# An attention step with coefficient rows fetched by DMA, a split of 1,792 and 256 columns, and near probabilities accumulated on TensorE

## The chip, the cores and the metric

The kernel runs on one core of one Trainium2 chip. The metric is device time in microseconds of one launch. Engines are named as in the profile: PE is TensorE, DVE is VectorE, ACT is ScalarE, POOL is GpSimd, SP is SyncE, whose queue issues the transfers.

## The reference

The input is two waveforms of 327,680 samples, cut into frames of 80, so that there are 2 x 4,096 tokens. The model is one block of three parts:

- a tokenizer: a projection to 256 features, LayerNorm, GELU;
- attention with 16 heads of 16 features, in which queries serve as keys too, and the score of two tokens is multiplied by 62, or by 63 where both fall into the same of 64 hash buckets;
- a feed-forward part with eight low-rank experts, of which each token takes two.

The attention, which is what the change touches:

```python
proj = jnp.einsum('bshe,en->bshn', qa, hyperplanes)
buckets = jnp.einsum('bshn,n->bsh', (proj >= 0).astype(jnp.int32), 2 ** jnp.arange(NH))
scores = jnp.einsum('bhsd,bhtd->bhst', q, q) / jnp.sqrt(jnp.float32(E))
same = (b_hs[:, :, :, None] == b_hs[:, :, None, :]).astype(scores.dtype)
attn = jax.nn.softmax(scores * (NB - 2 + same), axis=-1)
out = jnp.einsum('bhst,bhtd->bhsd', attn, v)
```

## The kernel before

The launch has three stages: the tokenizer and the projections in 16 groups of 512 tokens, then the attention, then the experts in 16 groups again. The attention takes most of the span.

**The attention loop.** There are 32 heads (2 sequences of 16 heads), taken two at a time, in 16 passes of a hardware loop. The body of the loop is unrolled into 128 steps. A step is one tile of 128 keys against one half (2,048) of the queries of one head. The loop order in a head is half, then key tile, so that 32 steps in a row accumulate into one PSUM bank `acc[half]`.

**A step.** The 2,048 query columns of a step are dealt with in two ways. For the first 1,536 (`MULT`), PE makes the scores (`scores`, L718: two matmuls of 512 columns into `x_pair`, one into `x_single`), DVE multiplies them by 62 or 63 into SBUF (`scale`, L1048, once for 1,024 columns and once for 512), and ACT takes the exponential (L608). The factors are made by DVE for each step (`coefficient`, L1027) by comparing bucket numbers. For the last 512 (`EXPD`), PE makes two sets of scores (`masked_scores`, L730: a far one L735 and a near one L736), in which the pairs that don't belong are pushed to a very low value; ACT takes one exponential of both (L606), and POOL adds the near half to the far half (L528), since one of the two is zero everywhere.

**Values.** Then PE multiplies by the values (`values`, L738, L746): keys on the contraction axis, 16 features, a column of ones and padding as 32 stationary columns, and the 2,048 probabilities as the moving operand in four matmuls of 512 columns, float32. Each of the four goes to a column group of its own of the array (`tile_position=(0, 32 * j)`), and writes its own 32 partitions of `acc[half]`.

**Order on PE.** In step n PE issues `scores(n + 2)`, `values(n)`, `masked_scores(n + 2)`. `work` has four slots. The rows that shift the scores of a next head are prepared by POOL in 28 pieces of 256 columns on 64 partitions (`piece`, L498 to L511), one piece per step from step 20 of a head on, and DVE makes the one-hot rows of a next head in one go behind step 12 (`onehot`, L1003 to L1008). At the end of 32 tiles ACT copies `acc` (L600), PE turns it in four transposes (L754), DVE divides (L1032, L1038), and POOL adds the result to `hidden` (L519).

## Time and profile before

| | before |
|---|---|
| time, median of 3 runs | 6007.96 us (6002.07 to 6010.64) |
| profiled execution, its span from first to last instruction | 6016.2 us |
| mean granted TensorE clock | 0.940 of full |
| busy: DVE | 5478.6 us (91%) |
| busy: PE | 5328.8 us (89%) |
| busy: ACT | 4931.4 us (82%) |
| busy: POOL | 3597.2 us (60%) |
| moved by DMA | 143.36 MB |

The profiled execution has no time of its own beside its span; it is 8 us (0.14%) longer than the median. PE's busy time counts each matmul up to its modelled end, with the pipeline's emptying, so that it says little on how much room PE has; for that one reads when one matmul starts after another.

### The profile page before, as it was taken

The page shows a single profiled execution, that of the slowest core. Times are in us where ns is not written, and L with a number is a line of the kernel's source. Part 1 is how long each engine was busy: PE and PEld are TensorE (multiplying, and loading weights), DVE is VectorE, ACT ScalarE, POOL GpSimd, SP SyncE. Part 2 cuts the span into 40 slices and gives each one's busy share as a digit, 9 for nine tenths or more (in the row PEclk, how much of TensorE's full clock was granted, in tenths as well). Part 3 has the DMA queues.
Part 4 walks back from the last instruction along what each step waited for, and adds up shares of the span by engine and source line. Part 5 has one row for each costly group of instructions (what it writes and reads, how often), then busy time and mean ns, then how long its engine had stood idle before and what let it go on. Part 6 is the DMA issues. An engine that isn't in the chain of part 4 may idle for free.

```text
span 6016.2 us, 98440 instructions
## 1 busy us (share of the span) xinstructions
PE 5328.8 (89%) x28752; PEld 1461.6 (24%) x28752; DVE 5478.6 (91%) x7586; ACT 4931.4 (82%) x4323; POOL 3597.2 (60%) x3083
## 2 busy tenths in 40 slices
PE   6749989898989899898989898998999898999999
PEld 3422222222222122222222122222222222222266
DVE  6659999999999999999999999999999999999833
ACT  1119989898999899998989899999999898999811
POOL 2216666666666666666666676666666666666511
PEclk7769999999999999999999999999999999999978
DMA  2230111111111001111111111011111111110000
GB/s 73 74 89 14 21 22 21 22 21 22 21 22 21 16 7 21 22 21 22 21 22 21 22 21 22 6 17 22 21 22 21 22 21 22 21 22 1 1 25 31
DMA packets 193951, 143.36 MB, mean 24 GB/s; under 512 B 142499, under 2 KB 181500, under 8 KB 183036
## 3 DMA queue, kind: packets, MB, share of 16 engines
q1 hardware_dynamic: 193340, 136.11, 12.4%
q8 instruction: 274, 4.49, 0.3%
q14 instruction: 337, 2.76, 0.2%
HBM read 101.47 MB, written 34.60 MB: 23 GB/s over the span
## 4 chain that ended last, share of the span: by engine, by line
POOL 45%; issue 27%; PE 15%; DVE 8%; ACT 2%; POOLq 2%; DVEq 0%; DMA 0%; SPq 0%; ACTq 0%
POOL work L528 31%; POOL q_op L498 7%; PE psum L746 4%; DVE work L1048 4%; PE psum L725 3%; POOL q_near L508 2%; POOL q_op L511 2%; POOL q_near L506 2%; ACT work L608 2%; PE psum L735 1%; DVE coeff L1027 1%; PE psum L815 1%; PE psum L728 1%; PE psum L736 1%; PE psum L809 1%
## 5 line engine op out<-in xcount | busy, mean ns | idle before, releaser
L1048 DVE TENSOR_TENSOR work<-psum,coeff 128x1024 f32<-128x1024 f32 (+1 forms) x4096 | 3713.5, 947 | 131.2 <-PE psum L725 126.0
L528 POOL TENSOR_TENSOR work<-work 128x512 f32<-128x512 f32 x2048 | 2642.8, 1290 | 1789.4 <-ACT work L606 1595.4
L608 ACT ACTIVATE work<-work 128x1536 f32<-128x1536 f32 x2048 | 3077.5, 1503 | 176.9 <-DVE work L1048 176.6
L746 PE MATMUL psum<-work,v_op 128*32 128x512 f32 x16384 | 2224.7, 613 | 192.7 <-POOL work L528 129.4
L606 ACT ACTIVATE work<-psum 128x1024 f32<-128x1024 f32 x2048 | 2133.7, 1042 | 242.6 <-PE psum L736 202.1
L725 PE MATMUL psum<-q_op,k_op 128*128 128x512 f16 x4096 | 1266.2, 392 | 325.2 <-DVE work L1048 205.0
L1027 DVE TENSOR_SCALAR coeff<-codes,code_col 128x1536 bf16<-128x1536 bf16 x2048 | 1470.5, 719 | 23.2 <-issue 23.2
L735 PE MATMUL psum<-q_op,k_op 128*128 128x512 f16 x2048 | 805.6, 393 | 8.0 <-ACT work L606 7.3
L728 PE MATMUL psum<-q_op,k_op 128*128 128x512 f16 x2048 | 793.2, 387 | 0.0
L736 PE MATMUL psum<-q_near,k_op 128*128 128x512 f16 x2048 | 783.3, 382 | 0.0
L746 PEld LDWEIGHTS psum<-work,v_op 128*32 128x32 f32 x16384 | 361.6, 108 | 1137.9 <-ACT work L608 638.0
L735 PEld LDWEIGHTS psum<-q_op,k_op 128*128 128x128 f16 x2048 | 196.2, 96 | 1756.1 <-ACT work L606 1632.6
L725 PEld LDWEIGHTS psum<-q_op,k_op 128*128 128x128 f16 x4096 | 267.8, 98 | 1033.5 <-DVE work L1048 854.8
L498 POOL TENSOR_TENSOR q_op<-q_op,nu_b 64x256 f16<-64x256 f16 x496 | 429.1, 865 | 41.6 <-POOL work L528 5.1
L477 POOL TENSOR_TENSOR rstd<-var_e,neg_half 128x4 f32<-128x4 f32 x48 | 62.9, 1311 | 450.5 <-DVE var_e L842 450.5
L728 PEld LDWEIGHTS psum<-q_op,k_op 128*128 128x128 f16 x2048 | 204.1, 100 | 253.6 <-issue 19.4
L736 PEld LDWEIGHTS psum<-q_near,k_op 128*128 128x128 f16 x2048 | 202.7, 99 | 1.8 <-issue 0.3
L574 ACT ACTIVATE work<-psum 128x1024 f32<-128x1024 f32 x16 | 16.4, 1025 | 219.1 <-PE psum L662 219.1
L508 POOL TENSOR_TENSOR q_near<-q_near,near_add 64x256 f16<-64x256 f16 x124 | 109.0, 879 | 9.7
L511 POOL TENSOR_TENSOR q_op<-q_op,far_add 64x256 f16<-64x256 f16 x124 | 107.9, 870 | 9.7
L506 POOL TENSOR_TENSOR q_near<-nu_b,neg_near 64x256 f16<-64x256 f16 x124 | 105.0, 847 | 9.7
L668 PE MATMUL psum<-work,q_op 128*128 128x512 f32 x128 | 88.5, 853 | 19.0 <-ACT work L574 19.0
(116 smaller groups left out, 1905.4 us busy)
## 6 DMA issues: line engine op xcount, KB each, us to landing
codes<-code_rows SPq DMA_DIRECT2D x32, 1024.0 KB, 8.1
k_op<-q_parts SPq DMA_DIRECT2D x128, 128.0 KB, 5.0
q_op<-q_parts SPq DMA_DIRECT2D x128, 128.0 KB, 5.5
nu_b<-nu_rows SPq DMA_DIRECT2D x32, 512.0 KB, 12.7
v_rows<-work SPq DMA_DIRECT2D x16, 512.0 KB, 3.0
q_parts<-work SPq DMA_DIRECT2D x32, 256.0 KB, 3.2
q_near_parts<-work SPq DMA_DIRECT2D x32, 256.0 KB, 3.3
v_op<-v_rows SPq DMA_DIRECT2D x32, 256.0 KB, 11.1
```

The costliest lines, as they stand in the source:

```text
L498: ins = pool.tensor_tensor(to, to, nu_b[up, cols], ALU.mult)
L508: ins = pool.tensor_tensor(near, near, near_add[up, c, cols], ALU.add)
L528: pool.tensor_tensor(to, to, work[:, n % P_SLOTS, HALF:], ALU.add).then_inc(mixed, 1)
L606: act.activation(work[:, n % P_SLOTS, MULT:], x_masked, ACT.Exp, scale=FAR * SCORE).then_inc(masked_exp, 1)
L608: act.activation(work[:, n % P_SLOTS, 0:MULT], work[:, n % P_SLOTS, 0:MULT], ACT.Exp, scale=SCORE).then_inc(probs_ready, 1)
L725: mm = pe.matmul(x_pair[:, j * BANK:(j + 1) * BANK], keys, q_op[odd][:, q0:q0 + BANK], start=True, stop=True)
L728: pe.matmul(x_single[n % 2], keys, q_op[odd][:, q0:q0 + BANK], start=True, stop=True).then_inc(single_ready, 1)
L735: pe.matmul(x_far, keys, q_op[odd][:, half * HALF + MULT:(half + 1) * HALF], start=True, stop=True)
L736: pe.matmul(x_near, keys, q_near[odd][:, half, :], start=True, stop=True).then_inc(masked_ready, 1)
L746: mm = pe.matmul(acc[half][32 * j:32 * (j + 1), :], v_op[odd][:, t, :], work[:, n % P_SLOTS, j * BANK:(j + 1) * BANK], start=(t == 0), sto ...
L1027: dve.tensor_scalar(coeff[:, n % C_SLOTS, :], codes[odd][:, half * HALF:half * HALF + MULT], code_col[odd][:, t:t + 1], FAR, ALU.is_equal, ...
L1048: dve.tensor_tensor(work[:, n % P_SLOTS, q0:q0 + width], tile, coeff[:, n % C_SLOTS, q0:q0 + width], ALU.mult).then_inc(scaled, 1)
```

## The change

Five things change together.

- **Coefficients.** DVE no longer compares bucket numbers in each step. Once per head it makes a table of 64 rows (one for each bucket) by 3,584 columns of one byte (`coefficients`), SP stores it in HBM (`keep_coefficients`), and POOL issues one indirect DMA per key tile (`fetch_coefficients`), which brings to each of the 128 partitions the row of its key's bucket: 128 x 3,584 bytes, three tiles ahead, into four slots.
- **Split.** `MULT` is 1,792 and `EXPD` 256. PE makes `x_pair` (1,024 columns) and `x_rest` (768), both with one buffer; far and near masked scores, 256 columns each, share one bank, and there are two such banks.
- **Order of steps.** The two halves of the queries alternate, so that two steps share a key tile and a fetched row (`place`).
- **Near probabilities.** POOL does not add them. PE multiplies them by the values too: for each of the four column groups one more matmul of 64 columns into the last 64 columns of `acc`. The columns of a step are dealt to the groups in runs of 32. POOL keeps an operation on one element per step (`pace`).
- **Order on PE.** `values` is called twice per step, for groups 0 and 1 and for groups 2 and 3. Step n is now: `pair_scores(n + 2)`, `values(n, (0, 1))`, `rest_scores(n + 2)`, `masked_scores(n + 2)`, `values(n, (2, 3))`.

Beside these, the sums of a head are turned by DVE's 32 x 32 transposes straight from `acc` (`sums_turned`) in place of ACT's copy and PE's transposes, the jobs of a next head on DVE are spread over seven steps (`next_head`), and the pieces on POOL are 22 for a head, on 128 partitions.

```diff
-MULT = 1536
+MULT = 1792
 EXPD = HALF - MULT
+REST = MULT - CHUNK
...
-STEPS = 2 * (SEQ // HALF) * TT
+HALVES = SEQ // HALF
+STEPS = 2 * HALVES * TT
 HEAD_STEPS = STEPS // 2
+TILES = STEPS // HALVES
+ROW = HALVES * MULT
 
 
...
-C_SLOTS, P_SLOTS = 3, 4
+C_SLOTS, P_SLOTS = 4, 4
+AHEAD = 3
...
+    coeff_rows = [nc.dram_tensor(f"coeff_rows{i}", (BUCKETS, ROW), UINT8).ap() for i in range(2)]
...
-        x_pair, x_single = banks(0, 2), [banks(2, 1), banks(3, 1)]
-        x_masked, x_far, x_near = banks(4, 2), banks(4, 1), banks(5, 1)
+        x_pair = banks(0, 2)
+        x_rest = banks(2, 2)[:, 0:REST]
+        x_masked = [banks(4, 1), banks(5, 1)]
...
-        PIECES = SEQ // PIECE + 12
+        PIECES = SEQ // PIECE + 6
...
+        def place(n):
+
+            return n // HEAD_STEPS, n % HEAD_STEPS // HALVES, n % HALVES
...
+            def keep_coefficients(h, odd):
+                sp.wait_ge(coeff_made, h * HALVES + HALVES)
+                sp.dma_start(coeff_rows[odd], coeff_sb[P // 2:P, :]).then_inc(coeff_stored, 16)
...
-                    to = q_op[odd][up, cols]
-                    ins = pool.tensor_tensor(to, to, nu_b[up, cols], ALU.mult)
+                    to = q_op[odd][:, cols]
+                    ins = pool.tensor_tensor(to, to, nu_b[:, cols], ALU.mult)
...
+            def fetch_coefficients(odd, t):
+
+                pool.indirect_dma_start(coeff[:, t % C_SLOTS, :], None, coeff_rows[odd],
+                                        bass.IndirectOffsetOnAxis(row_of[odd][:, t:t + 1], 0)).then_inc(coeff_in[t % C_SLOTS], 16)
...
-                        pool.wait_ge(masked_exp, pair * STEPS + (n + 2))
-                        to = work[:, n % P_SLOTS, MULT:HALF]
-                        pool.tensor_tensor(to, to, work[:, n % P_SLOTS, HALF:], ALU.add).then_inc(mixed, 1)
+                        tile = n // HALVES + AHEAD
+                        if n % HALVES == 0:
+                            pool.wait_ge(scaled, pair * (2 * STEPS) + (2 * n + 2))
+                            if tile == TT:
+                                pool.wait_ge(row_of_ready, pair * 2 + 2)
+                                pool.wait_ge(coeff_stored, pair * 32 + 32)
+                        pool.wait_ge(masked_exp, pair * STEPS + (n + 3))
+                        pool.wait_ge(mixed, pair * STEPS + (n + 1))
+                        pool.tensor_tensor(pace[:, :], pace[:, :], pace[:, :], ALU.mult).then_inc(mixed, 1)
+                        if n % HALVES == 0:
+                            if tile < TILES:
...
-            def scores(pair, n):
-
-                odd, half, t = n // HEAD_STEPS, n // TT % 2, n % TT
-                keys = k_op[odd][:, t * P:(t + 1) * P]
-                pe.wait_ge(scaled, pair * (2 * STEPS) + (2 * n + 2))
+            def pair_scores(pair, n):
+
+                odd, t, half = place(n)
+                pe.wait_ge(scaled, pair * (2 * STEPS) + (2 * n + 1))
                 for j in range(2):
                     q0 = half * HALF + j * BANK
-                    mm = pe.matmul(x_pair[:, j * BANK:(j + 1) * BANK], keys, q_op[odd][:, q0:q0 + BANK], start=True, stop=True)
+                    mm = pe.matmul(x_pair[:, j * BANK:(j + 1) * BANK], k_op[odd][:, t * P:(t + 1) * P], q_op[odd][:, q0:q0 + BANK], start=True, stop=True)
                 mm.then_inc(pair_ready, 1)
-                q0 = half * HALF + CHUNK
-                pe.matmul(x_single[n % 2], keys, q_op[odd][:, q0:q0 + BANK], start=True, stop=True).then_inc(single_ready, 1)
+
+            def rest_scores(pair, n):
+
+                odd, t, half = place(n)
+                pe.wait_ge(scaled, pair * (2 * STEPS) + (2 * n + 2))
+                for at, width in ((0, BANK), (BANK, REST - BANK)):
+                    q0 = half * HALF + CHUNK + at
+                    mm = pe.matmul(x_rest[:, at:at + width], k_op[odd][:, t * P:(t + 1) * P], q_op[odd][:, q0:q0 + width], start=True, stop=True)
+                mm.then_inc(rest_ready, 1)
 
             def masked_scores(pair, n):
 
-                odd, half, t = n // HEAD_STEPS, n // TT % 2, n % TT
+                odd, t, half = place(n)
                 keys = k_op[odd][:, t * P:(t + 1) * P]
                 pe.wait_ge(masked_exp, pair * STEPS + (n + 1))
-                pe.matmul(x_far, keys, q_op[odd][:, half * HALF + MULT:(half + 1) * HALF], start=True, stop=True)
-                pe.matmul(x_near, keys, q_near[odd][:, half, :], start=True, stop=True).then_inc(masked_ready, 1)
-
-            def values(pair, n):
-
-                odd, half, t = n // HEAD_STEPS, n // TT % 2, n % TT
-                if t == 0:
-                    pe.wait_ge(acc_free, pair * 4 + (n // TT + 1))
-                pe.wait_ge(probs_ready, pair * STEPS + (n + 1))
-                pe.wait_ge(mixed, pair * STEPS + (n + 1))
-                for j in range(4):
-                    mm = pe.matmul(acc[half][32 * j:32 * (j + 1), :], v_op[odd][:, t, :], work[:, n % P_SLOTS, j * BANK:(j + 1) * BANK],
-                                   start=(t == 0), stop=(t == TT - 1), tile_position=(0, 32 * j))
-                mm.then_inc(probs_used, 1)
-
-            def turn(rounds, half):
-
-                pe.wait_ge(acc_copied, rounds + 1)
-                for i in range(4):
-                    mm = pe.transpose(acc[half][:, i * P:(i + 1) * P], att_sb[:, half, i * P:(i + 1) * P], eye_sb[:, :])
-                mm.then_inc(acc_turned, 1)
+                pe.matmul(x_masked[n % 2][:, 0:EXPD], keys, q_op[odd][:, half * HALF + MULT:(half + 1) * HALF], start=True, stop=True)
+                pe.matmul(x_masked[n % 2][:, EXPD:], keys, q_near[odd][:, half, :], start=True, stop=True).then_inc(masked_ready, 1)
+
+            def values(pair, n, groups):
+
+                odd, t, half = place(n)
+                if groups[0] == 0:
+                    if t == 0:
+                        pe.wait_ge(acc_free, pair * 4 + (odd * HALVES + half + 1))
+                    pe.wait_ge(probs_ready, pair * STEPS + (n + 1))
+                    pe.wait_ge(masked_exp, pair * STEPS + (n + 3))
+                probs = work[:, n % P_SLOTS, 0:HALF].rearrange("p (a j r) -> p j a r", j=4, r=32)
+                near = work[:, n % P_SLOTS, HALF:].rearrange("p (a j r) -> p j a r", j=4, r=32)
+                for j in groups:
+                    pe.matmul(acc[half][32 * j:32 * (j + 1), :], v_op[odd][:, t, :], probs[:, j, :, :],
+                              start=(t == 0), stop=False, tile_position=(0, 32 * j))
+                for j in groups:
+                    mm = pe.matmul(acc[half][32 * j:32 * (j + 1), BANK - EXPD // 4:], v_op[odd][:, t, :], near[:, j, :, :],
+                                   start=False, stop=(t == TT - 1), tile_position=(0, 32 * j))
+                if groups[-1] == 3:
+                    mm.then_inc(probs_used, 1)
...
-                        scores(pair, n + 2)
-                        values(pair, n)
+                        pair_scores(pair, n + 2)
+                        values(pair, n, (0, 1))
+                        rest_scores(pair, n + 2)
                         masked_scores(pair, n + 2)
+                        values(pair, n, (2, 3))
...
-            def coefficient(pair, n):
-                odd, half, t = n // HEAD_STEPS, n // TT % 2, n % TT
-                if t == 0 and half == 0:
-                    dve.wait_ge(code_col_ready, pair * 2 + (odd + 1))
-                dve.tensor_scalar(coeff[:, n % C_SLOTS, :], codes[odd][:, half * HALF:half * HALF + MULT], code_col[odd][:, t:t + 1],
-                                  FAR, ALU.is_equal, ALU.add).then_inc(coeff_ready, 1)
...
+            def next_head(at, h, odd, nth, b, local):
+
+                if at == 0:
+                    key_hot(nth, odd)
+                elif at == 1:
+                    masks(odd)
+                elif at == 2:
+                    query_hot(odd)
+                elif at in (4, 5):
+                    coefficients(h, odd, at - 4)
+                elif at == 6:
+                    rows_of(odd, b, local)
...
+            def sums_turned(h, half):
+                dve.wait_ge(probs_used, (h * HEAD_STEPS + HEAD_STEPS + P_SLOTS - 1) + half)
+                dve.transpose(sums[:, half * (TT // 2):(half + 1) * (TT // 2), :].rearrange("p a d -> p (a d)"), acc[half]).then_inc(acc_free, 1)
+
...
-                dve.tensor_tensor(work[:, n % P_SLOTS, q0:q0 + width], tile, coeff[:, n % C_SLOTS, q0:q0 + width], ALU.mult).then_inc(scaled, 1)
+                odd, t, half = place(n)
+                dve.tensor_tensor(work[:, n % P_SLOTS, q0:q0 + width], tile, coeff[:, t % C_SLOTS, half * MULT + q0:half * MULT + q0 + width],
+                                  ALU.mult).then_inc(scaled, 1)
 
...
-                dve.wait_ge(scaled, pair * (2 * STEPS) + 3)
-                coefficient(pair, 0)
                 for n in range(STEPS):
-                    if n + 1 < STEPS:
-                        if n >= 2:
-                            dve.wait_ge(scaled, pair * (2 * STEPS) + (2 * n + 1))
-                        coefficient(pair, n + 1)
+                    tile = n // HALVES
                     dve.wait_ge(probs_used, pair * STEPS + (n + 1))
-                    dve.wait_ge(coeff_ready, pair * STEPS + (n + 1))
+                    if n % HALVES == 0:
+                        dve.wait_ge(coeff_in[tile % C_SLOTS], pair * (16 * TILES // C_SLOTS) + (tile // C_SLOTS + 1) * 16)
                     dve.wait_ge(pair_ready, pair * STEPS + (n + 1))
                     scale(pair, n, x_pair, 0, CHUNK)
-                    dve.wait_ge(single_ready, pair * STEPS + (n + 1))
-                    scale(pair, n, x_single[n % 2], CHUNK, BANK)
-                    for at, what in ((8, sums_inverted), (9, attended)):
+                    dve.wait_ge(rest_ready, pair * STEPS + (n + 1))
+                    scale(pair, n, x_rest, CHUNK, REST)
```

## Rows read from the trace of the kernel before

**Rows 1.** The page: span, busy time of two engines, chain that ended last by engine.

```profile
span 6016.2 us, 98440 instructions
...
PE 5328.8 (89%) x28752; PEld 1461.6 (24%) x28752; DVE 5478.6 (91%) x7586; ACT 4931.4 (82%) x4323; POOL 3597.2 (60%) x3083
...
POOL 45%; issue 27%; PE 15%; DVE 8%; ACT 2%; POOLq 2%; DVEq 0%; DMA 0%; SPq 0%; ACTq 0%
```

**Rows 2.** Busy time by windows: length, engines' busy us (instructions), clock, DMA.

```profile
1000.00:2000.00 1000.00, 907.27 (x5119) 208.96 (x5118) 971.59 (x1225) 918.56 (x796) 661.98 (x577) 0.97 0.12 19
```

**Rows 3.** Source line L608, one exponential per step: count, durations, first and last start.

```profile
L608 ACT ACTIVATE work<-work x2048: 1473/1489/1663, 456.4 to 5692.1; 128x1536 f32<-128x1536 f32 x187
```

**Rows 4.** Timeline of DVE: start us, us to the end, what, count.

```profile
2908.06 0.64 DVE L1027 TENSOR_SCALAR coeff<-codes,code_col 128x1536 bf16<-128x1536 bf16 x1
2908.61 1.81 DVE L1048 TENSOR_TENSOR work<-psum,coeff 128x1024 f32<-128x1024 f32 x2
2910.34 0.64 DVE L1027 TENSOR_SCALAR coeff<-codes,code_col 128x1536 bf16<-128x1536 bf16 x1
```

**Rows 5.** Timeline of all engines over one step, ACT's and PE's rows.

```profile
2893.00 1.51 ACT L608 ACTIVATE work<-work 128x1536 f32<-128x1536 f32 x1
...
2894.38 1.05 ACT L606 ACTIVATE work<-psum 128x1024 f32<-128x1024 f32 x1
2894.46 0.38 PE L728 MATMUL psum<-q_op,k_op 128*128 128x512 f16 x1
...
2894.77 1.07 PE L746 MATMUL psum<-work,v_op 128*32 128x512 f32 x8
...
2895.28 1.52 ACT L608 ACTIVATE work<-work 128x1536 f32<-128x1536 f32 x1
...
2895.77 0.39 PE L735 MATMUL psum<-q_op,k_op 128*128 128x512 f16 x1
...
2895.99 0.38 PE L736 MATMUL psum<-q_near,k_op 128*128 128x512 f16 x1
```

**Rows 6.** Timeline of PE in windows inside that value block, early and late.

```profile
2894.77 0.64 PE L746 MATMUL psum<-work,v_op 128*32 128x512 f32 x4
...
2895.22 0.61 PE L746 MATMUL psum<-work,v_op 128*32 128x512 f32 x4
```

**Rows 7.** Timeline of PE near the end: float32 matmuls one behind another.

```profile
5814.94 0.59 PE L815 MATMUL psum<-base_sb,work 128*128 128x256 f32 x2
5815.37 0.59 PE L818 MATMUL psum<-lora_b_sb,work 128*128 128x256 f32 x2
5815.80 0.60 PE L804 MATMUL psum<-eye_sb,e_w 128*8 128x128 f32 x4
5816.24 0.49 PE L791 MATMUL psum<-eye_sb,work 128*128 128x128 f32 x3
```

**Rows 8.** Groups by line and form, POOL: busy us, mean ns, idle before.

```profile
L528 POOL TENSOR_TENSOR work<-work 128x512 f32<-128x512 f32 x2048 | 2642.8, 1290 | 1789.4 <-ACT work L606 1595.4 <-POOL q_op L498 114.9 <-POOL q_near L506 28.8
...
L498 POOL TENSOR_TENSOR q_op<-q_op,nu_b 64x256 f16<-64x256 f16 x496 | 429.1, 865 | 41.6 <-POOL work L528 5.1
```

**Rows 9.** Timeline of DVE: first and last of five one-hot instructions of a head.

```profile
2943.38 1.29 DVE L1003 TENSOR_SCALAR k_op<-codes,bucket_col 64x4096 f16<-64x4096 bf16 x1
...
2946.86 2.28 DVE L1007 TENSOR_SCALAR q_op<-codes,bucket_col 64x4096 f16<-64x4096 bf16 x1
2949.18 0.19 DVE L1008 COPY code_col<-code_cols 128x32 f32<-128x32 f32 x1
```

**Rows 10.** Timeline of PE where the loop starts anew, idle time in brackets.

```profile
3081.04 0.38 PE L736 MATMUL psum<-q_near,k_op 128*128 128x512 f16 x1
3085.57 1.03 PE L725 MATMUL psum<-q_op,k_op 128*128 128x512 f16 x2 [4.15 <-issue]
...
3089.65 0.68 PE L725 MATMUL psum<-q_op,k_op 128*128 128x512 f16 x2
```

**Rows 11.** DMA issues: count, KB each, median us from issue to landing.

```profile
codes<-code_rows SPq DMA_DIRECT2D x32, 1024.0 KB, 8.1
...
v_op<-v_rows SPq DMA_DIRECT2D x32, 256.0 KB, 11.1
```

More of the change, by code:

```diff
@@ L97, in audio_tower @@
         wait_carrier = sb("wait_carrier", [1, 1], FP32)
+        pace = sb("pace", [1, 1], FP32)
         neg_half = sb("neg_half", [P, SUB], FP32)
@@ L107, in audio_tower @@
         codes = [sb(f"codes{i}", [P, SEQ], BF16) for i in range(2)]
[L108 removed]
+        row_of = [sb(f"row_of{i}", [P, TT], UINT32) for i in range(2)]
+        coeff_sb = sb("coeff_sb", [P, ROW], UINT8)
         v_op = [sb(f"v_op{i}", [P, TT, 32], FP32) for i in range(2)]
         nu_b = sb("nu_b", [P, SEQ], FP16)
[L111 removed]
         near_add = sb("near_add", [P, 2, EXPD], FP16)
@@ L255, in audio_tower @@
         onehots = sem("onehots")
+        plain_rows = sem("plain_rows")
         shift_rows = sem("shift_rows")
-        code_col_ready = sem("code_col_ready")
-        coeff_ready = sem("coeff_ready")
+        row_of_ready = sem("row_of_ready")
+        coeff_made = sem("coeff_made")
+        coeff_stored = sem("coeff_stored")
+        coeff_in = [sem(f"coeff_in{i}") for i in range(C_SLOTS)]
         pair_ready = sem("pair_ready")
-        single_ready = sem("single_ready")
+        rest_ready = sem("rest_ready")
         masked_ready = sem("masked_ready")
@@ L453, in _ @@
                     load_head(0, pair * 2 + odd, odd)
+                    keep_coefficients(pair * 2 + odd, odd)
             with sp.Fori(0, HEADS // 2) as pair:
@@ L456, in _ @@
                     load_head(1, pair * 2 + odd, odd)
+                    keep_coefficients(HEADS + pair * 2 + odd, odd)
             def out_group(g):
@@ L472, in _ @@
             pool.wait_ge(consts_set, 3)
+            pool.memset(pace[:, :], 1.0).then_inc(mixed, 1)
+            pool.wait_ge(mixed, 1)
             pool.wait_ge(first_in, 16 * FIRST_LOADS)
@@ L505, in piece @@
+                    ins = pool.tensor_tensor(to, to, nu_b[:, cols], ALU.mult)
+                else:
+                    c, what = divmod(i - SEQ // PIECE, 3)
+                    all_cols = slice(c * HALF + MULT, (c + 1) * HALF)
+                    near = q_near[odd][:, c, :]
                     if what == 0:
-                        ins = pool.tensor_tensor(near, nu_b[up, all_cols], neg_near[up, :], ALU.mult)
+                        ins = pool.tensor_tensor(near, near, nu_b[:, all_cols], ALU.mult)
@@ L521, in _ @@
+            pool.wait_ge(plain_rows, 3)
+            pool.wait_ge(row_of_ready, 1)
+            pool.wait_ge(coeff_stored, 16)
+            for tile in range(AHEAD):
+                fetch_coefficients(0, tile)
             FIRST_PIECE = 20
@@ L525, in _ @@
                     for n in range(STEPS):
-                        pool.wait_ge(masked_exp, pair * STEPS + (n + 2))
-                        to = work[:, n % P_SLOTS, MULT:HALF]
-                        pool.tensor_tensor(to, to, work[:, n % P_SLOTS, HALF:], ALU.add).then_inc(mixed, 1)
+                        tile = n // HALVES + AHEAD
[9 more added lines that the diff above has]
+                            if tile < TILES:
+                                fetch_coefficients(tile // TT, tile % TT)
+                            else:
+                                with pool.If(pair < ALL_HEADS // 2 - 1):
+                                    if tile == TILES:
+                                        pool.wait_ge(row_of_ready, pair * 2 + 3)
+                                        pool.wait_ge(coeff_stored, pair * 32 + 48)
+                                        pool.tensor_tensor(ones_row[:, 0:1], ones_row[:, 0:1], ones_row[:, 0:1], ALU.mult)
+                                    fetch_coefficients(0, tile - TILES)
                         if FIRST_PIECE <= n < FIRST_PIECE + PIECES:
-                            pool.wait_ge(mixed, pair * STEPS + (n + 1))
+                            pool.wait_ge(mixed, pair * STEPS + (n + 2))
                             if n == FIRST_PIECE:
@@ L757, in _ @@
             pe.wait_ge(first_shifts, 3)
             for n in range(2):
-                scores(0, n)
+                pair_scores(0, n)
+                rest_scores(0, n)
                 masked_scores(0, n)
@@ L1082, in _ @@
                     head_pair(b * (HEADS // 2) + p, b, p)
-            sums_inverted(2 * ALL_HEADS - 1, 1)
-            attended(2 * ALL_HEADS - 1, 1)
-            dve.wait_ge(att_added, 2 * ALL_HEADS + 1)
+            for half in range(HALVES):
+                sums_turned(ALL_HEADS - 1, half)
+            sums_inverted(ALL_HEADS - 1)
+            attended(ALL_HEADS - 1)
+            dve.wait_ge(att_added, ALL_HEADS + 1)
             def experts_input(g):
```

155 lines of the change are left out of this document (71 added, 84 removed).

## The prediction, made before the changed kernel ran

> **What bounds the kernel now.** The page comes first. DVE is busy for 91% of the span and PE for 89% [rows 1], which would make DVE the bound with PE close behind, but both are averages, and PE's counts each matmul to its modelled end. The chain that ended last is mostly POOL and issue time [rows 1], so no one engine holds it all. The windows show that the attention is even: DVE 97%, ACT 92%, PE 91% of a stretch [rows 2]. So I look at single steps.
>
> One exponential of line 608 runs per step; 2,048 of them start between 456.4 and 5692.1 us [rows 3]. That is 5235.7 us of attention, 2.558 us per step on the mean, and 6016.2 - 5235.7 = 780.5 us outside it. A plain step takes 2.28 us: on DVE from one coefficient instruction to the next (2908.06 to 2910.34) without a pause [rows 4], and on ACT from one large exponential to the next (2893.00 to 2895.28) [rows 5]. Two engines tie. The difference to 2.558 is in bursts: the one-hot job of a next head holds DVE for 6.0 us (2943.38 to 2949.37) [rows 9]; where POOL has a piece, 1.29 us for the addition and 0.87 us for the piece [rows 8], with the issue between, make a step of about 2.5; and each new pass of the loop stops PE for 4.15 us for its instructions, after which one step of PE lasts 4.08 us (3085.57 to 3089.65) [rows 10].
>
> How full is PE really? Only starts tell. Two full-array matmuls of 512 float16 columns start 0.22 us apart (2895.77, 2895.99) [rows 5]; more exactly, a float32 pass of 256 columns takes 0.215 us (two from 5814.94 to 5815.37), and one of 128 columns 0.11 us (four from 5815.80 to 5816.24) [rows 7]. I take 0.215 for 512 columns of float16. A visit to the value matmuls, from the start of the last score matmul before it (2894.46) to the first masked one behind it (2895.77), is 1.31 us [rows 5]; less 0.215 for the score matmul itself it is 1.095. So PE needs 5 x 0.215 + 1.095 = 2.17 us of a step of 2.28. It has hardly any room, and this decides the case.
>
> **What a visit is made of.** The eight records of a visit (two float32 passes for each of four column groups) start in two bunches: four at 2894.77 and four 0.45 us later [rows 6]. A pass of 512 columns takes 2 x 0.215 = 0.43 us by itself [rows 7]. So four groups run side by side, and a group's second pass waits for its first: 0.86 us of streaming in all, whatever number of groups has work. The other 1.095 - 0.86 = 0.235 us is what it costs to go from full-array matmuls to column groups and back.
>
> **The change part by part.**
>
> Value matmuls in two calls. Between the calls stand full-array matmuls, which need all four groups, so the calls can't overlap. Each call has two groups with two passes of 512 columns each: 0.86 us again, and 0.235 to come and go. That is 1.095 us per call where it was 1.095 per step. The trace shows no visit with two groups. From below, if time went by the number of matmuls, a call would stream for 0.43; from above it is 0.86. I take 0.86, since one pass alone in the whole array [rows 7] and four side by side [rows 6] take the same 0.43. The Trainium skill (TensorE: Matmul & The Clock Gate, Measured speedup vs the span model) speaks against this part of the change: a pack of tiles lasts as long as one of its matmuls and some 4 ns more for each further tile. By it two groups cost what four cost and the step comes to the 3.38 us below; if cost went by the count, it would be near 2.4. The starts of four within 0.02 us agree with it; no run here shows two.
>
> Near probabilities on PE. Each call gets two passes of 64 columns per group more. Half of the 0.11 us for 128 columns is 0.055, so 0.11 us a call; if a pass this short cost as much as one of 128 columns, 0.22 a call. I take 0.11. A call is 1.205 us, two are 2.41.
>
> Scores. The full-array columns of a step fall from 2,560 to 1,024 + 768 + 512 = 2,304: 4.5 x 0.215 = 0.97 us.
>
> Sum for PE: 0.97 + 2.41 = 3.38 us per step, where it was 2.17. The bounds: 2.91 if coming and going cost nothing (0.97 + 2 x 0.97), 3.60 with the dear short passes.
>
> DVE. The coefficient instruction goes (0.55 us between starts); the two multiplications take 1.73 us for 1,536 columns [rows 4], so about 2.02 for 1,792. The one-byte factors aren't in the trace; at the worst I take the whole 2.28 of before. The jobs of a next head come one per step, the longest known 2.28 us [rows 9], on a DVE that has 3.38 - 2.02 = 1.36 us spare in each step. If that cover were gone, 31 bursts of 6 us would be back, 190 us.
>
> ACT. Today 0.90 us for 1,024 masked columns and 1.38 for 1,536 (starts in rows 5). By columns it is 0.45 + 1.61 = 2.06, at most 0.90 + 1.61 = 2.51. Under 3.38 either way, so neither the 256 columns moved to it nor the 512 taken away show.
>
> POOL. The 1.29 us addition goes, and with it nothing on the path, since PE sets the pace. The one-element operation costs at most as much. Pieces work on 128 partitions instead of 64: 0.87 us as now, or at most double. In the 6.8 us of two steps that is at most 2 x (1.29 + 1.73) = 6.0 us with a fetch to issue beside it, 4.3 with the likely piece.
>
> Fetches. One brings 448 KB and is issued some five steps, 17 us, before its first use. The nearest rows: 1,024 KB of codes land in 8.1 us, 256 KB of values in short runs in 11.1 us [rows 11]. Both fit, so I cost it at nothing; the cover is these five steps. SP gains one store per head, behind its loads, with a whole head of time.
>
> Waits. On PE `pair_scores` now waits for the first multiplication of the step before, `rest_scores` for the second, and behind each stands all else on PE's queue. With PE at 3.38 us a step: pair scores 0 to 0.43, call 0.43 to 1.63, rest 1.63 to 1.96, masked 1.96 to 2.17, call to 3.38. DVE multiplies from about 0.6 to 1.8 and 2.2 to 3.1, ACT's large exponential ends near 4.8. `pair_scores` of the next step needs 1.8 at 3.38, `rest_scores` needs 3.1 at 5.0, and the values of this tile need 4.8 at 7.2. Each has 1.5 us or more in hand, so I expect PE not to wait at all.
>
> Once per pass and per launch. Fifteen new passes stop PE as now: 4.15 us and 4.08 - 2.28 = 1.8 us of slow step after it [rows 10], 6 x 15 = 90 us, which no longer hides in a mean. The first table, its store and first fetch delay the start by 15 us (one landing of 8 to 11 us [rows 11] and some of the store). The end of a head, whose first accumulation waits for DVE's transposes, I put at nothing, at most 1 us x 32.
>
> Sum: 780.5 + 2,048 x 3.38 = 6,922 + 90 + 15 gives 7,808 us against the span of 6016.2. The median of the runs shown is 8 us under that span, so 7,800 us.
>
> **The rivals.**
>
> *Two groups cost half of four.* If the streaming of a call went by the number of its matmuls, a call would be 0.235 + 0.97 / 2 = 0.72 us and a step 0.97 + 1.44 = 2.41: 780.5 + 4,936 + 105 - 8 = 5,810 us, 3% faster. For it: no visit of two groups is in the trace. Against it: four passes start together and the next four only when the first are through [rows 6], and a pass alone is no shorter [rows 7]. It decides the sign from the point where a call costs less than 0.77 us (the step then under 2.50). Chance 0.05.
>
> *Coming and going cost nothing on a full PE.* Then a step is 2.91 and the time 780.5 + 5,960 + 105 - 8 = 6,840 us. Against it: 0.235 was measured with nothing else left to do for PE in between only if ACT was on time, and it was, since its 1,024-column exponential had ended by 2895.43 [rows 5]. Chance 0.04.
>
> *The fetch sets the pace.* If fetches didn't overlap and each took the 11.1 us of the slowest row [rows 11], two steps would take 11.1: 780.5 + 11,366 + 105 = 12,250 us. Against it: three are in flight. Chance 0.03.
>
> *Runs of 32 columns are read slowly.* The moving operand is now gathered from 16 runs of 32; no row shows that. At half the rate a call is 2.17 and a step 5.31: 780.5 + 10,875 + 105 - 8 = 11,750 us. Chance 0.04.
>
> **How the numbers follow.** The forecast, PE as the bound at about 3.38, has 0.84. Its range: 3.60 instead of 3.38 is 450 us more, 8,250, and a few waits put 8,300; below, half of the coming and going hidden is 480 us less, and 7,100 leaves room for that and the start. The range 7,100 to 8,300 leaves the four rivals out, 0.16 together. Two measurements of this kernel within 0.2% can't be told apart; faster by more is the first rival, 0.05; a cancelling of gains and losses within 0.2% gets 0.01; slower has 0.94.
>
> **What the profile after would show.** Two bunches of value matmuls per step, each some 1.2 us from its first start to the next full-array start; two records of the first pass together instead of four; PE's largest waits gone and DVE waiting on PE's pair and rest scores; DVE and ACT busy for about 60% of the attention, DMA near 70 GB/s, the granted clock near 1. If a call takes some 0.7 us, or PE waits long for ACT, DVE or a fetch, the prediction is wrong at that step.

## The result, and the profile after

The changed kernel takes 7736.06 us (median of 4 runs, 7730.01 to 7736.48), the kernel before 6009.3 us beside it (4 runs, 6002.07 to 6012.05). The ratio is 1.2873, with a 95% interval of 1.2854 to 1.2891. The prediction was 7,800 us, with a range of 7,100 to 8,300.

The page of the changed kernel, the lines that answer to [rows 1] and [rows 8], and the fetch among the DMA issues (its number is the median us to landing):

```profile
span 7733.6 us, 134787 instructions
...
PE 7479.6 (97%) x46928; PEld 2775.5 (36%) x46928; DVE 5112.4 (66%) x5634; ACT 4828.5 (62%) x4259; POOL 2135.4 (28%) x3905
...
PE 92%; issue 5%; DVE 1%; POOL 1%; ACT 0%; DMA 0%; SPq 0%; DVEq 0%; POOLq 0%
...
L1111 DVE TENSOR_TENSOR work<-psum,coeff 128x1024 f32<-128x1024 f32 (+1 forms) x4096 | 4456.5, 1091 | 2241.8 <-PE psum L759 1765.3
...
L649 ACT ACTIVATE work<-work 128x1792 f32<-128x1792 f32 x2048 | 3476.6, 1698 | 269.4 <-DVE work L1111 42.9
L647 ACT ACTIVATE work<-psum 128x512 f32<-128x512 f32 x2048 | 1222.7, 597 | 1955.7 <-PE psum L777 1955.5
...
coeff<-coeff_rows,row_of POOLq DMA_INDIRECT x1024, 4.0
```

Before, POOL held the largest share of the chain that ended last, and PE 15% of it [rows 1]. Now PE holds 92%. The idle column turns round with it: DVE's multiplication (L1111) and ACT's masked exponential (L647) wait for score matmuls, 1,765 and 1,956 us. A fetch lands in 4.0 us.

The window and the exponential of a step, which answer to [rows 2] and [rows 3]:

```profile
1000.00:2000.00 1000.00, 995.38 (x6463) 346.87 (x6464) 673.50 (x639) 675.89 (x590) 283.16 (x546) 1.00 0.30 82
```

```profile
L649 ACT ACTIVATE work<-work x2048: 1688/1697/1702, 462.8 to 7412.0; 128x1792 f32<-128x1792 f32 x187
```

PE is busy for 99.5% of the stretch at a granted clock of 1.00, so the longer time is not a slower clock. The attention takes 6949.2 us, 3.395 us a step on the mean (before 2.558), and 784.4 us lie outside it (before 780.5).

One step on PE, the timeline that answers to [rows 5] and [rows 6]:

```profile
3999.70 0.60 PE L759 MATMUL psum<-q_op,k_op 128*128 128x512 f16 x2
4000.24 1.05 PE L790 MATMUL psum<-work,v_op 128*32 128x512 f32 x4
4001.12 0.28 PE L793 MATMUL psum<-work,v_op 128*32 128x64 f32 x4
4001.34 0.50 PE L768 MATMUL psum<-q_op,k_op 128*128 128x512 f16 x2
4001.67 0.27 PE L776 MATMUL psum<-q_op,k_op 128*128 128x256 f16 x1
4001.78 0.27 PE L777 MATMUL psum<-q_near,k_op 128*128 128x256 f16 x1
4001.98 1.05 PE L790 MATMUL psum<-work,v_op 128*32 128x512 f32 x4
4002.86 0.28 PE L793 MATMUL psum<-work,v_op 128*32 128x64 f32 x4
4003.08 0.61 PE L759 MATMUL psum<-q_op,k_op 128*128 128x512 f16 x2
```

From one pair of score matmuls to the next it is 3.38 us (3999.70 to 4003.08), with no idle time in brackets. A call, from the start of the last score matmul before it (4001.78) to the first behind it (4003.08), is 1.30 us; less the 0.11 of that matmul's 256 columns (L776 and L777 start 0.11 apart) it is 1.19. There are two such calls in a step, with half of the matmuls of 512 columns that the one visit of before had.

PE's waits over the whole span, the lines of that view that belong to the attention loop (total us, times, longest us):

```profile
PE psum L759 <- issue: 23.2, 15, 2.2
...
PE psum L759 <- DVE work L1111: 14.2, 13, 8.5
...
PE psum L790 <- ACT work L649: 0.6, 1, 0.6
```

In the attention loop PE waits for ACT once, for 0.6 us. It waits for DVE's multiplication at the first step (8.5 us) and briefly at restarts of the loop. The 15 restarts stop it for issue for 23.2 us together, no more than 2.2 each (before 4.15 in the one shown [rows 10]). Between one restart and the next, PE has no stop above 0.1 us.

### The profile page after: what moved, and what is told of

The parts are those of the page before. It is cut to its first block, busy times and chain, and to the rows that moved or that the text cites. A ratio compares the mean times of both kernels' runs of the same rounds, so it can differ in the third digit from the quotient of the medians.

```text
span 7733.6 us, 134787 instructions
## 1 busy us (share of the span) xinstructions
PE 7479.6 (97%) x46928; PEld 2775.5 (36%) x46928; DVE 5112.4 (66%) x5634; ACT 4828.5 (62%) x4259; POOL 2135.4 (28%) x3905
## 4 chain that ended last, share of the span: by engine, by line
PE 92%; issue 5%; DVE 1%; POOL 1%; ACT 0%; DMA 0%; SPq 0%; DVEq 0%; POOLq 0%
PE psum L790 51%; PE psum L759 14%; PE psum L768 11%; PE psum L793 6%; PE psum L776 3%; PE psum L777 3%; PE psum L853 1%; PE psum L847 1%; PE psum L835 1%; PE psum L856 0%; DVE work L884 0%; POOL work L507 0%; POOL work L509 0%; PE psum L849 0%; PE psum L836 0%
## 5 line engine op out<-in xcount | busy, mean ns | idle before, releaser
L1111 DVE TENSOR_TENSOR work<-psum,coeff 128x1024 f32<-128x1024 f32 (+1 forms) x4096 | 4456.5, 1091 | 2241.8 <-PE psum L759 1765.3
L790 PE MATMUL psum<-work,v_op 128*32 128x512 f32 x16384 | 4313.3, 605 | 1.0 <-ACT work L649 0.6
L649 ACT ACTIVATE work<-work 128x1792 f32<-128x1792 f32 x2048 | 3476.6, 1698 | 269.4 <-DVE work L1111 42.9
L647 ACT ACTIVATE work<-psum 128x512 f32<-128x512 f32 x2048 | 1222.7, 597 | 1955.7 <-PE psum L777 1955.5
L793 PEld LDWEIGHTS psum<-work,v_op 128*32 128x32 f32 x16384 | 956.3, 110 | 2557.3 <-issue 2557.0
L759 PE MATMUL psum<-q_op,k_op 128*128 128x512 f16 x4096 | 1241.6, 385 | 90.0 <-DVE q_op L1088 52.1
L543 POOL DMA_INDIRECT coeff<-coeff_rows,row_of x1024 | 1086.7, 1061 | 265.8 <-POOL pace L565 108.6
L793 PE MATMUL psum<-work,v_op 128*32 128x64 f32 x16384 | 1155.2, 219 | 0.0
L790 PEld LDWEIGHTS psum<-work,v_op 128*32 128x32 f32 x16384 | 591.1, 108 | 1307.7 <-issue 1305.7
L768 PE MATMUL psum<-q_op,k_op 128*128 128x512 f16 (+1 forms) x4096 | 1023.8, 332 | 0.0
L776 PE MATMUL psum<-q_op,k_op 128*128 128x256 f16 x2048 | 558.8, 273 | 0.0
L777 PE MATMUL psum<-q_near,k_op 128*128 128x256 f16 x2048 | 558.8, 273 | 0.0
L520 POOL TENSOR_TENSOR q_op<-q_op,nu_b 128x256 f16<-128x256 f16 x496 | 335.8, 677 | 23.6
L759 PEld LDWEIGHTS psum<-q_op,k_op 128*128 128x128 f16 x4096 | 233.5, 98 | 280.5 <-DVE q_op L1088 52.2
L776 PEld LDWEIGHTS psum<-q_op,k_op 128*128 128x128 f16 x2048 | 200.6, 98 | 243.3 <-issue 1.1
L777 PEld LDWEIGHTS psum<-q_near,k_op 128*128 128x128 f16 x2048 | 200.6, 98 | 23.4
L620 ACT ACTIVATE work<-psum 128x1024 f32<-128x1024 f32 x16 | 16.4, 1023 | 218.8 <-PE psum L697 218.8
```

The source lines that it names most:

```text
L520: ins = pool.tensor_tensor(to, to, nu_b[:, cols], ALU.mult)
L543: pool.indirect_dma_start(coeff[:, t % C_SLOTS, :], None, coeff_rows[odd], bass.IndirectOffsetOnAxis(row_of[odd][:, t:t + 1], 0)).then_inc ...
L647: act.activation(work[:, n % P_SLOTS, MULT:], x_masked[n % 2], ACT.Exp, scale=FAR * SCORE).then_inc(masked_exp, 1)
L649: act.activation(work[:, n % P_SLOTS, 0:MULT], work[:, n % P_SLOTS, 0:MULT], ACT.Exp, scale=SCORE).then_inc(probs_ready, 1)
L759: mm = pe.matmul(x_pair[:, j * BANK:(j + 1) * BANK], k_op[odd][:, t * P:(t + 1) * P], q_op[odd][:, q0:q0 + BANK], start=True, stop=True)
L768: mm = pe.matmul(x_rest[:, at:at + width], k_op[odd][:, t * P:(t + 1) * P], q_op[odd][:, q0:q0 + width], start=True, stop=True)
```

## The experiments

**The number of visits to the column groups: e1, e2, e3, e4.** Theory: a visit costs the same whatever number of groups has work in it, so the second visit is the loss. Rival: the loss is in the near matmuls, the runs of 32 columns, or the fetch.

e1 gives the second call's groups to the first:

```diff
-                        values(pair, n, (0, 1))
+                        values(pair, n, (0, 1, 2, 3))
                         rest_scores(pair, n + 2)
                         masked_scores(pair, n + 2)
-                        values(pair, n, (2, 3))
```

> Theory A (visits): a visit to the column groups costs the same 1.2 us whether two or four groups have work, so the second call doubled it. One call then needs 0.97 + 1.205 = 2.18 us of PE per step; the step falls to what the next engine allows, 2.2 to 2.5, and the time to 5,350 to 5,950 us, near 5,640. Theory B (the rest of the change): the strided value matmuls, the near matmuls or the fetch make the step long, and the two calls only share it out. Then one call saves at most one coming and going, 0.235 us a step, and the time is 7,250 to 7,740 us.

Measured: 5723.36 us (4 runs, 5721.07 to 5728.65), ratio to the kernel before 0.9528 (0.9512 to 0.9544). That is 2,013 us less than the changed kernel, and faster than the kernel before. A step of e1 on PE:

```profile
3001.63 0.59 PE L759 MATMUL psum<-q_op,k_op 128*128 128x512 f16 x2
3002.24 1.07 PE L790 MATMUL psum<-work,v_op 128*32 128x512 f32 x8
3003.12 0.30 PE L793 MATMUL psum<-work,v_op 128*32 128x64 f32 x8
3003.35 0.50 PE L768 MATMUL psum<-q_op,k_op 128*128 128x512 f16 x2
```

Four groups pass in 1.11 us from first start to the next full-array start (3002.24 to 3003.35). Two groups took 1.10 in the changed kernel (4000.24 to 4001.34). Where the changed kernel's window has PE alone near 100%, e1's has three engines near one another:

```profile
1000.00:2000.00 1000.00, 942.69 (x9160) 381.06 (x9156) 918.18 (x904) 913.90 (x836) 402.32 (x780) 0.99 0.42 116
```

e2 keeps both calls, one right behind the other, with no score matmul between them:

```diff
                         values(pair, n, (0, 1))
+                        values(pair, n, (2, 3))
                         rest_scores(pair, n + 2)
                         masked_scores(pair, n + 2)
-                        values(pair, n, (2, 3))
```

> The two calls stand one behind the other, with no score matmuls between. Theory A: groups 2 and 3 start while 0 and 1 are at work, so the visit is as long as with one call and the time is that of the one-call kernel within 1%. Theory B, or if a call had to end before the next begins: 0.97 + 0.235 + 2 x 0.97 = 3.15 us a step, about 7,270 us.

Measured: 5731.49 us (one run), 0.14% from e1. So it is not the call that costs, nor the order of groups, but the full-array matmuls between two calls.

e3 makes four visits of one group each, with score matmuls between all of them:

```diff
-                        values(pair, n, (0, 1))
+                        values(pair, n, (0,))
                         rest_scores(pair, n + 2)
-                        masked_scores(pair, n + 2)
-                        values(pair, n, (2, 3))
+                        values(pair, n, (1,))
+                        masked_scores(pair, n + 2, lambda: values(pair, n, (2,)))
+                        values(pair, n, (3,))
```

> Four calls with one group each, with score matmuls between all of them. Theory A: 0.97 + 4 x 1.205 = 5.79 us a step, 784 + 11,860 + 40 = 12,680 us. Theory B, value time by the number of matmuls: only the coming and going grows, by 2 x 0.235 = 0.47 us a step over the 3.38 of the changed kernel, about 8,700 us.

In the last two steps of each pass, groups 1, 2 and 3 stand behind one another, so that those steps have two visits.

Measured: 12515.85 us (one run), 1.3% under the number expected. Its step on PE, with one group in each visit:

```profile
3000.87 0.50 PE L768 MATMUL psum<-q_op,k_op 128*128 128x512 f16 x2
3001.30 1.04 PE L792 MATMUL psum<-work,v_op 128*32 128x512 f32 x2
3002.18 0.28 PE L795 MATMUL psum<-work,v_op 128*32 128x64 f32 x2
3002.39 0.28 PE L776 MATMUL psum<-q_op,k_op 128*128 128x256 f16 x1
...
3006.62 0.50 PE L768 MATMUL psum<-q_op,k_op 128*128 128x512 f16 x2
```

A visit of one group lasts 1.09 us (3001.30 to 3002.39), as long as one of four. The step is 5.75 us (3000.87 to 3006.62). So the step is 2.19 with one visit (the shorter of e1's plain steps, which alternate with 2.27), 3.38 with two and 5.75 with four, some 1.19 us for each visit more. The Trainium skill (TensorE: Matmul & The Clock Gate, Measured speedup vs the span model) has a pack of tiles last about as long as one of its matmuls. These three runs agree with it for one, two and four groups.

e4 does this one part to the kernel before, and nothing else:

```diff
-                        values(pair, n)
+                        values(pair, n, (0, 1))
                         masked_scores(pair, n + 2)
+                        values(pair, n, (2, 3))
```

> The kernel before with nothing changed but its value matmuls in two calls, groups 0 and 1 before the masked scores and 2 and 3 behind them. Theory A: 5 x 0.215 + 2 x 1.095 = 3.27 us a step on PE, 780 + 6,690 + 90 = 7,560 us. Theory B: the value matmuls read their columns in one run here, and there is no near matmul and no fetch, so only one coming and going is added: 2.17 + 0.235 = 2.4 us on PE against a step of 2.28, 6,010 to 6,300 us.

Measured: 7687.03 us (one run). The split alone gives nearly the whole of the changed kernel's time. Two visits of e4, with contiguous columns and no near matmuls:

```profile
3003.41 0.60 PE L725 MATMUL psum<-q_op,k_op 128*128 128x512 f16 x2
...
3004.16 1.05 PE L747 MATMUL psum<-work,v_op 128*32 128x512 f32 x4
3005.15 0.39 PE L735 MATMUL psum<-q_op,k_op 128*128 128x512 f16 x1
...
3006.67 0.60 PE L725 MATMUL psum<-q_op,k_op 128*128 128x512 f16 x2
```

The plain step is 3.26, as forecast, but the time is 127 us above the forecast of 7,560. My estimate had left out the one-hot jobs on DVE, which still stand out of the longer step: the steps around one such job took 7.01 and 4.80 us, 5.3 more than two plain ones, some 165 us for 31 jobs. It had also left out PE's transposes at the end of 32 tiles, 64 steps of some 3.75 us or 30 us in all. Against these, the restarts took less than the 90 us that stood in the estimate, some 47.

**The price of the near matmuls, and of coming and going: e5, e9.** e5 leaves the near matmuls out of the changed kernel:

```diff
                 for j in groups:
-                    pe.matmul(acc[half][32 * j:32 * (j + 1), :], v_op[odd][:, t, :], probs[:, j, :, :],
-                              start=(t == 0), stop=False, tile_position=(0, 32 * j))
-                for j in groups:
-                    mm = pe.matmul(acc[half][32 * j:32 * (j + 1), BANK - EXPD // 4:], v_op[odd][:, t, :], near[:, j, :, :],
-                                   start=False, stop=(t == TT - 1), tile_position=(0, 32 * j))
+                    mm = pe.matmul(acc[half][32 * j:32 * (j + 1), :], v_op[odd][:, t, :], probs[:, j, :, :],
+                              start=(t == 0), stop=(t == TT - 1), tile_position=(0, 32 * j))
```

> The changed kernel with its near matmuls left out (so the near probabilities are missing from the result). Theory A: PE sets the pace with the sum of its terms, so the near matmuls' own time comes straight off: 2 x 0.11 to 0.12 us a step, 3.38 to 3.15, and 784 + 6,450 + 40 = 7,270 us (7,240 to 7,300). Rival: near matmuls run in the shadow of others (groups in flight, the emptying of the array), and leaving them out saves under 100 us.

Measured: 7285.5 us (one run), 451 us less, which is 0.22 us a step or 0.11 a call. A visit and the step of e5:

```profile
3003.55 0.61 PE L759 MATMUL psum<-q_op,k_op 128*128 128x512 f16 x2
3004.08 1.05 PE L790 MATMUL psum<-work,v_op 128*32 128x512 f32 x4
3005.07 0.50 PE L768 MATMUL psum<-q_op,k_op 128*128 128x512 f16 x2
...
3006.70 0.60 PE L759 MATMUL psum<-q_op,k_op 128*128 128x512 f16 x2
```

The visit with columns gathered in 16 runs of 32 takes 0.99 us (3004.08 to 3005.07); e4's with 512 contiguous columns takes 0.99 too (3004.16 to 3005.15). So the runs of 32 cost nothing.

e9 takes e1 and puts the near matmuls of all four groups into a visit of their own, behind the masked scores:

```diff
-                        values(pair, n, (0, 1, 2, 3))
+                        values(pair, n, (0, 1, 2, 3), (0,))
                         rest_scores(pair, n + 2)
                         masked_scores(pair, n + 2)
+                        values(pair, n, (0, 1, 2, 3), (1,))
```

> The one-call kernel with the near matmuls of all four groups moved behind the masked scores: the same value work, one more visit to the column groups. Theory A (a visit has a fixed cost of coming and going, 0.235 us by the estimate, whatever is done in it): PE goes from 2.19 to 2.43 us a step; about 100 of 128 steps of a pass grow by 0.2, the steps with other work less: 6,050 to 6,150 us. Rival: coming and going costs nothing on a full PE: 5,700 to 5,750 us, as with one call.

Measured: 6026.85 us (6 runs, 6014.81 to 6034.28), ratio 1.0035 (1.0022 to 1.0048); e1 had 0.9528. The visit with almost nothing to stream:

```profile
3001.89 0.60 PE L759 MATMUL psum<-q_op,k_op 128*128 128x512 f16 x2
...
3003.87 0.27 PE L777 MATMUL psum<-q_near,k_op 128*128 128x256 f16 x1
3004.08 0.32 PE L793 MATMUL psum<-work,v_op 128*32 128x64 f32 x8
3004.33 0.61 PE L759 MATMUL psum<-q_op,k_op 128*128 128x512 f16 x2
```

From L777's start to L759's it is 0.46 us; less 0.11 for L777 the visit takes 0.35, of which two passes of 64 columns are 0.11. The rest, 0.24, is coming and going, on a PE that has more work on either side. In a plain step of 2.43 to 2.44 us it is paid in full; the time as a whole came out just under the expected band. Those of e1's plain steps that were 2.27 grow by 0.16 only, and the long steps around DVE's jobs for a next head hide the visit. The Trainium skill (TensorEngine Tiling (Array Packing), Key Properties) says that a change of the tiling mode drains TensorE, without a price. Here the price is 0.24 us there and back.

**Near probabilities on PE or on POOL: e8, e6.** e8 makes only this part of the change in the kernel before. The contiguous groups of before would not line up with the near columns, so the columns are dealt in runs of 32:

```diff
-                        pool.tensor_tensor(to, to, work[:, n % P_SLOTS, HALF:], ALU.add).then_inc(mixed, 1)
+                        pool.tensor_tensor(pace[:, :], pace[:, :], pace[:, :], ALU.mult).then_inc(mixed, 1)
...
+                for j in range(4):
+                    mm = pe.matmul(acc[half][32 * j:32 * (j + 1), BANK - EXPD // 4:], v_op[odd][:, t, :], near[:, j, :, :],
+                                   start=False, stop=(t == TT - 1), tile_position=(0, 32 * j))
```

> The kernel before with one part of the change alone: near probabilities multiplied on PE (four more matmuls of 128 columns in the one call, columns dealt to the groups in runs of 32, which leaves the queries of the result in another order), none added on POOL. Theory A: PE goes from 2.17 to 2.17 + 2 x 0.11 = 2.39 us, above the 2.28 of a plain step, while the steps of about 2.53 with a piece on POOL fall to 2.39: about 100 steps of a pass lose 0.1 and 25 gain 0.15, 6,110 us (5,980 to 6,250). Rival: POOL's addition was the chain, and taking it away pays by itself: 5,900 us or less.

Measured: 6019.19 us (10 runs, 6004.45 to 6024.61), ratio 1.0018 (1.0009 to 1.0028). A step of e8:

```profile
2894.37 1.07 PE L751 MATMUL psum<-work,v_op 128*32 128x512 f32 x8
2895.25 0.40 PE L754 MATMUL psum<-work,v_op 128*32 128x128 f32 x8
...
2896.77 0.64 PE L751 MATMUL psum<-work,v_op 128*32 128x512 f32 x4
```

The plain step is 2.40 us, as the theory had it, which would be over 200 us more than the 2.28 of before. The time did not follow, because the kernel before doesn't have 2.28 everywhere. Read from the starts of the pair scores, steps in which POOL has a piece and an addition took 2.52 to 2.55 us before in the second of the two stretches of a pass that have pieces, and 2.38 in the first; in e8 both are 2.40. The step of a one-hot job took 8.27 before and 5.89 in e8. What PE pays in the plain steps comes back in the others; why the step of a one-hot job is so much shorter was not traced. The theory had the price in the plain step right, and its number for the whole was 91 us too high, since of what comes back it had counted only 25 steps of 0.15.

e6 takes e1 and puts the addition, now 256 columns, back on POOL:

```diff
-                        pool.tensor_tensor(pace[:, :], pace[:, :], pace[:, :], ALU.mult).then_inc(mixed, 1)
+                        to = work[:, n % P_SLOTS, MULT:HALF]
+                        pool.tensor_tensor(to, to, work[:, n % P_SLOTS, HALF:], ALU.add).then_inc(mixed, 1)
```

> One call of the value matmuls, and the near probabilities added by POOL as before the change, 256 columns a step. Theory A: PE falls from 2.19 to about 2.07 us a step, but ACT's two exponentials start 1.61 + 0.58 = 2.19 us apart in the one-call kernel, so little is gained: 5,600 to 5,720 us. Rival: POOL's addition comes late for the values, or holds up the pieces and the fetches, as the chain of waits of the kernel before suggests: 5,800 us and more.

Measured: 5740.17 us (4 runs, 5731.61 to 5752.65), ratio 0.9562 (0.9543 to 0.9582), no faster than e1. POOL in two steps of e6, with the matmul that waited for it:

```profile
2862.57 0.72 POOL L566 TENSOR_TENSOR work<-work 128x256 f32<-128x256 f32 x1 [0.45 <-DVE work L1107]
...
2863.44 0.99 POOL L543 DMA_INDIRECT coeff<-coeff_rows,row_of  x1
...
2864.45 0.68 POOL L520 TENSOR_TENSOR q_op<-q_op,nu_b 128x256 f16<-128x256 f16 x1
...
2865.51 0.72 POOL L566 TENSOR_TENSOR work<-work 128x256 f32<-128x256 f32 x1 [0.37 <-POOL q_op L520]
...
2866.38 1.06 PE L791 MATMUL psum<-work,v_op 128*32 128x512 f32 x8 [0.57 <-POOL work L566]
```

The addition (0.72) stands behind a fetch (0.99) and a piece (0.68), and PE waits for it, 143.0 us over the span. Plain steps are shorter than e1's, 2.13 to 2.15 instead of 2.19 to 2.27, and where a fetch and a piece fall into a step of this stretch it is 2.73. Gain and loss cancel, and my forecast of 5,600 to 5,720 had counted only the gain. Steps of 2.13 also show that ACT's 2.19 was no floor, as that forecast had it.

**The fetch: e7.** e7 takes e1 and fetches four rows once, in place of one per key tile, so that nearly all tiles are multiplied by the factors of other tiles:

```diff
-            for tile in range(AHEAD):
+            for tile in range(C_SLOTS):
                 fetch_coefficients(0, tile)
...
-                                fetch_coefficients(tile // TT, tile % TT)
...
-                                    fetch_coefficients(0, tile - TILES)
...
-                        dve.wait_ge(coeff_in[tile % C_SLOTS], pair * (16 * TILES // C_SLOTS) + (tile // C_SLOTS + 1) * 16)
+                        dve.wait_ge(coeff_in[tile % C_SLOTS], 16)
```

> The one-call kernel with four rows fetched at the start and none after (so most factors are those of wrong tiles). Theory A: the fetches are hidden, even at 2.2 us a step: 5,690 to 5,730 us, the same as with one call within 0.5%. Rival: the fetch, its issue on POOL or its 470 MB cost something that PE's 3.38 us covered: 5,660 us or less.

Measured: 5684.78 us (4 runs, 5681.26 to 5691.05), ratio 0.9466 (0.945 to 0.9482), 39 us under e1 and between the two expectations. Plain steps are the same in both, 2.19 and 2.27 in turn. In one restart of the loop the four steps took 17.96 us instead of e1's 19.06. Over all 15 restarts, read from the starts of the pair scores, they sum to 249 us in e7 and 273 in e1: 24 of the 36 us by which the two profiled spans differ (5683.2 and 5719.6). Most of the rest, 9 us, lies in the steps around DVE's jobs for a next head. So the fetch costs where the pipeline is already disturbed; by which wait was not found. In the changed kernel DVE waits for a fetch once, 9.3 us ahead of the first step; whether its restarts would be shorter without fetches was not run.

## Why the prediction was right

**The bound.** It held that PE, with 2.17 of 2.28 us, had hardly any room. With 3.38 us of work it holds 92% of the chain, and DVE and ACT wait for it. The trace of before bears out the 2.17: its shortest steps, from the starts of the pair scores, are 2.18 us. The 2.28 was one of several lengths of a plain step, 2.18 to 2.39.

**Two calls cost twice a visit.** Predicted 1.205 us a call and 3.38 a step; measured 1.19 and 3.38, with the score matmuls as much above their 0.97 as the two calls are under. The streaming of 0.86 whatever the number of groups is shown by e1 and e3, and the coming and going of 0.235 by e9 (0.24). e4 shows that this part alone carries the time, and e1 that without it the remaining parts together make the kernel 4.7% faster than before. Which of those parts earns it is open: of them only the near probabilities (e6, e8) and the fetch (e7) were tried by themselves.

**Near probabilities.** Predicted 0.11 a call; e5 gives 0.11.

**DVE, ACT, POOL and the fetch hidden.** PE waits 0.6 us for ACT in the whole attention. DVE and ACT are busy for 67 and 68% of a stretch, not the 60% forecast. By their records the two multiplications are 4456.5 / 2,048 = 2.18 us and ACT's two exponentials 2.29, but records overlap at their ends, and the forecasts of 2.02 and 2.06 went from start to start. So measured, DVE needs 2.08 (4000.67 to 4002.75 in the changed kernel) and ACT 2.13 (e6's plain steps) to 2.2 (3006.48 to 3008.68 in e1), both a little more than forecast and far below 3.38. The cover of DVE's jobs for a next head held: read from the starts of the pair scores, every step but the four around a restart is 3.38 us on the mean of the passes, also those with these jobs, which take up to 4.09 in e1. POOL's pieces on 128 partitions take less than those on 64 did: 0.68 us (L520, 335.8 us for 496), before 0.87 [rows 8]. A fetch lands in 4.0 us on the median and 11.0 at the longest, against a lead of 17.

**The sum.** It was 74 us too high against the span of 7733.6. The steps were right (2,047 x 3.38 = 6,919). The restarts were mis-sized, 90 us where 6949.2 - 6,919 = 30 are left over the plain steps (read from the starts of the pair scores, the four steps around a restart take 16.05 us on the mean, which is 38 us over plain steps in 15); the start too, 15 us where the first exponential begins 6.4 us later (462.8 against 456.4). For the restarts I took over that PE stops and then crawls as it had before; it stops for 2.2 us at most. The step behind the restart in the trace is 3.38 again (900.63 to 904.01):

```profile
900.63 0.60 PE L759 MATMUL psum<-q_op,k_op 128*128 128x512 f16 x2 [2.15 <-issue]
...
904.01 0.60 PE L759 MATMUL psum<-q_op,k_op 128*128 128x512 f16 x2
```

The crawl of before was a step at half the clock, which the prediction did not say. The windows of the step behind the restart, before and after (the granted clock is the third number from the end):

```profile
3085.57:3089.65 4.08, 4.08 (x13) 0.75 (x14) 2.35 (x3) 0.00 (x0) 0.00 (x0) 0.50 1.06 126
```

```profile
900.63:904.01 3.38, 3.38 (x23) 1.18 (x23) 2.18 (x2) 0.81 (x2) 0.18 (x1) 1.00 1.01 126
```

Behind its stop of 4.15 us the kernel before ran the step at a granted clock of 0.50, the level of 1.2 GHz; behind its stop of 2.15 us the changed kernel ran it at 1.00, the level of 2.4 GHz. It was not so at all restarts of the changed kernel: the 12 us from 1333 and those from 1768, at two others, have a granted clock of 0.86.

**The rivals.** Two groups at half the cost: fallen with e3, where one group costs what four cost. Coming and going free on a full PE: fallen with e9. The fetch as the pace: fallen with the 4.0 us and with a DVE that waits for a fetch only ahead of the first step, and e7 puts its whole price at 39 us in a kernel with steps of 2.2. Slow runs of 32: fallen with e4 beside e5, 0.99 us both.

## What to carry to other kernels

Matmuls that use a quarter of the array's columns belong in one visit with all four quarters at work: here a visit cost its longest group plus 0.24 us, so that splitting it for the sake of the order doubled it. Before a part is moved off an engine, look not at that engine's mean but at which steps it bounds; a part that takes 0.22 us of each plain step and returns it in the steps with a burst is worth nothing either way (e8, e6). A change of several parts can hide a gain: here the rest was worth 4.7%, and the second visit turned it into a loss of 29%.

## What the runs showed of the hardware that was not expected

- The loop's restart stopped PE for 68.5 us in 15 passes before and for 23.2 after, though the launch has 46,928 matmul records instead of 28,752. That is by PE's waits for issue in both traces; why it is less was not tried.
- Two calls on different groups right behind one another run as one: e2's 16 passes of 512 and 64 columns start in the same bunches as e1's.
- In e1, where three engines need nearly the same time, fetches that land far ahead of their use still cost 39 us, about two thirds of it at the restarts. What they delay there stays open.
